# Where the sum of the gathered rows stands in each edge tile of a two-layer graph attention kernel

**Profile.** One profiled execution on the slowest core, in us unless ns is written; L12 is line 12 of the kernel. 1 busy time (PEld: TensorE's weight loads), 2 busy tenths in 40 slices (PEclk: granted clock), 3 DMA queues, 4 the chain that ended last, 5 costly groups with the idle time before them and its releaser, 6 DMA issues.

```text
span 1388.3 us, 16222 instructions
## 1 busy us (share of the span) xinstructions
PE 1039.6 (75%) x5539; PEld 859.2 (62%) x5539; DVE 946.6 (68%) x1650; ACT 563.7 (41%) x736; POOL 609.0 (44%) x581
## 2 busy tenths in 40 slices
PE   5974555555542688799999999607987998999981
PEld 5963333333321578797778787405755997888871
DVE  6649878877884798545554455564568665999993
ACT  3304333333331798300443333411054324777770
POOL 1037777777774000014777777787300000333330
PEclk9989777677785789899999999856987899999995
DMA  9956667666676850238777766858413026999986
GB/s 336 358 193 172 198 189 203 198 196 198 195 200 156 209 141 24 80 110 258 225 231 225 234 190 201 264 158 228 112 68 121 4 102 269 398 402 402 401 341 189
DMA packets 85035, 290.87 MB, mean 210 GB/s; under 512 B 15970, under 2 KB 37768, under 8 KB 84341
## 3 DMA queue, kind: packets, MB, share of 16 engines
q0 software_dynamic: 34656, 145.11, 34.9%
q1 hardware_dynamic: 46822, 130.71, 27.7%
q10 hardware_dynamic: 3488, 14.16, 2.6%
HBM read 258.31 MB, written 31.62 MB: 209 GB/s over the span
## 4 chain that ended last, share of the span: by engine, by line
PE 36%; DMA 16%; DVE 16%; POOL 15%; issue 14%; ACT 2%; SPq 0%; DVEq 0%; POOLq 0%; ACTq 0%
DMA ring_d<-table_dst,dst_i 12%; PE ps L1473 10%; PE ps L1474 10%; PE ps L1475 10%; POOL dense_logits L588 7%; POOL ring_s L577 4%; POOL ring_d L583 4%; DVE ring_s L1026 3%; PE ps L1570 2%; DVE head_sum L1042 2%; DVE ring_s L1038 1%; DVE ring_d L1068 1%; PE ps L1504 1%; PE ps L1554 1%; DMA dl_b<-dense_logits 1%
## 5 line engine op out<-in xcount | busy, mean ns | idle before, releaser
L577 POOL DMA_INDIRECT ring_s<-table_src,src_i x168 | 169.7, 1010 | 317.1 <-DVE fd_stage L950 257.0
L1533 PE MATMUL ps<-hot_s,hot_d 128*125 128x512 f16 (+1 forms) x840 | 180.2, 379 | 159.2 <-DVE hot_s L1033 159.2
L1026 DVE TENSOR_TENSOR ring_s<-ring_s,ring_d 128x776 f32<-128x776 f32 (+1 forms) x168 | 162.1, 965 | 195.3 <-DMA ring_d<-table_dst,dst_i 195.1
L1533 PEld LDWEIGHTS ps<-hot_s,hot_d 128*125 128x125 f16 x840 | 113.5, 175 | 226.1 <-DVE hot_s L1033 169.5
L588 POOL DMA_INDIRECT dense_logits<-logits,cell_i x168 | 201.6, 1200 | 55.2 <-issue 48.4
L583 POOL DMA_INDIRECT ring_d<-table_dst,dst_i x168 | 167.1, 995 | 76.4 <-issue 42.9
L705 ACT ACTIVATE hot_d<-iota_h,dst_bias 128x626 f16<-128x626 f16 x84 | 68.6, 816 | 218.1 <-PE ps L1533 218.1
L1473 PE MATMUL ps<-wp,at 128*125 128x384 f32 x300 | 107.2, 357 | 11.4 <-issue 4.4
L617 POOL COPY gather_i<-lst 128x1 int32 (+1 forms) x16 | 7.4, 464 | 238.3 <-DVE lst L1393 143.0
L1474 PE MATMUL ps<-wp,at 128*125 128x384 f32 x300 | 105.0, 350 | 0.0
L1475 PE MATMUL ps<-wp,at 128*125 128x384 f32 x300 | 104.8, 349 | 0.0
(11 more groups left out here) (253 smaller groups left out, 2316.0 us busy)
## 6 DMA issues: line engine op xcount, KB each, us to landing
eraw<-in_moe_w_dram SPq DMA_DIRECT2D x50, 768.0 KB, 6.7
raw<-in_moe_w_dram SPq DMA_DIRECT2D x44, 768.0 KB, 7.1
dense_logits<-neg ACTq DMA_DIRECT2D x1, 12288.0 KB, 43.8
mix_w<-in_qkv_wT_dram SPq DMA_DIRECT2D x18, 384.0 KB, 6.3
dl_a<-dense_logits SPq DMA_DIRECT2D x2, 2187.5 KB
dl_b<-dense_logits SPq DMA_DIRECT2D x2, 2187.5 KB
y_in<-y_rows SPq DMA_DIRECT2D x5, 672.0 KB
ring_s<-table_src,src_i POOLq DMA_INDIRECT x168, 4.2
```

The lines of the kernel that those rows point to most:

```text
L577: pool.indirect_dma_start(out=ring_s[:, j, 0:WL[l]], out_offset=None, in_=table_src[l], in_offset=bass.IndirectOffsetOnAxis(ap=src_i[:, t: ...
L1026: dve.tensor_tensor(ring_s[:, j, 0:WL[l]], ring_s[:, j, 0:WL[l]], ring_d[:, j, 0:WL[l]], ALU.add).then_inc(z_ready[l], 1)
L1533: last = pe.matmul(ps[0:P, b, o:o + s1 - s0], hot_d[:, j, c * P:(c + 1) * P], hot_s[:, j, s0:s1], start=start and (n <= 5 or n == 9), stop ...
```

**Starting point.**

| | us |
|---|---|
| median of 3 runs | 1390.19 |
| lowest and highest run | 1387.32, 1390.58 |
| the profiled execution's own time | 1390.04 |
| its span, first to last instruction | 1388.3 |
| POOL busy in the span | 609.0 (44%) |
| DVE busy in the span | 946.6 (68%) |
| PE busy in the span | 1039.6 (75%) |

**Reference program.**

```python
def gatv2(x, src, dst, Ws, bs, Wd, bd, attn):
    H, D = attn.shape                      # layer 1: 8 heads of 96; layer 2: 1 head of 768
    fs = (x @ Ws + bs).reshape(-1, H, D)
    fd = (x @ Wd + bd).reshape(-1, H, D)
    e = jax.nn.leaky_relu(fs[src] + fd[dst], 0.2)
    logits = jnp.einsum('ehd,hd->eh', e, attn)
    m = jax.ops.segment_max(logits, dst, num_segments=N)
    ex = jnp.exp(logits - m[dst])
    denom = jax.ops.segment_sum(ex, dst, num_segments=N)
    alpha = ex / denom[dst]
    out = jax.ops.segment_sum(alpha[:, :, None] * fs[src], dst, num_segments=N)
    return jax.nn.elu(out)
```

**Change tried.** In each tile DVE waits for the landing first, then does an instruction of the tile one back (`heads` in loop 1, `weigh` in loop 2), then the sum of this tile, and the `total` of the tile one back after the rest. `turn`, its semaphores and POOL's count are taken out.

```diff
-TURN_LAG = 3
...
-        edge_turn = [sem(f"edge_turn{l}") for l in range(2)]
...
                     if t + G < ET:
-                        pool.sem_inc(edge_turn[l], 1)
                         gather_src(t + G)
                         gather_dst(t + G)
...
-            def turn(l, t):
-
-                if TURN_LAG <= t < ET - G + TURN_LAG:
-                    dve.wait_ge(edge_turn[l], t - TURN_LAG + 1)
+            def landed_rows(l, t):
+
+                dve.wait_ge(gathered[t % G], gathers(l, t))
 
             def edge_sum(l, t):
 
                 j = t % G
-                dve.wait_ge(gathered[j], gathers(l, t))
                 dve.tensor_tensor(ring_s[:, j, 0:WL[l]], ring_s[:, j, 0:WL[l]], ring_d[:, j, 0:WL[l]], ALU.add).then_inc(z_ready[l], 1)
...
                 for t in range(ET):
-                    turn(0, t)
+                    landed_rows(0, t)
                     if t >= 1:
-                        total(t - 1)
+                        heads(t - 1)
                     edge_sum(0, t)
                     if t + 1 < ET:
                         hot(t + 1)
                     weigh(t)
-                    heads(t)
+                    if t >= 1:
+                        total(t - 1)
+                heads(ET - 1)
                 total(ET - 1)
...
                 for t in range(ET):
-                    turn(1, t)
+                    landed_rows(1, t)
+                    if t >= 1:
+                        weigh(t - 1)
+                    edge_sum(1, t)
                     if t >= 1:
                         total(t - 1)
-                    edge_sum(1, t)
-                    weigh(t)
                     if t >= PROJ_FROM:
                         project(t - PROJ_FROM)
+                weigh(ET - 1)
                 total(ET - 1)
```

**Estimate beforehand.** POOL's back-to-back issues bound both edge loops, with scatters lengthened by DVE's sum. Loop 1 -7 + 2 + 1 = -4 and loop 2 -4 + 2 = -2 took 1390.04 to 1384, called 1383 leaning to cheaper starts; range 1369 to 1397.

**After the run.** The edit saved 0.64% of the run time.

In 20 runs of each kernel the changed one has a median of 1380.69 us (1367.54 to 1396.95), the kernel before 1388.74 (1382.97 to 1393.56); the ratio is 0.9936 [0.9911, 0.9961], 8 to 9 us less. The forecast was 1383 and faster. The spread is new: 29 us where before had 11. The profiled execution is one of the longest of the 20, 1391.27 with a span of 1389.5 against 1388.3 before, so its trace shows the mechanism and not the gain.

The account below looks back on a forecast made before the run.

Parts of the forecast that it names:

- What lengthens the scatter: Both loops: DVE's sum shuts POOL out until 0.13 before its end; excess 19.0 us in loop 1, 10.0 in loop 2.
- The good rhythm: Loop 1, new order: scatter free, gather_src waits 0.04 on average, a turn of 3.84 us; mostly this: chance 0.52.
- The bad rhythm: Loop 1, new order: each scatter caught by the sum is put off 0.68, and the next is caught again; turn 4.48.
- The share of the bad rhythm in loop 1: One fifth of loop 1's turns, between none and three tenths; mean turn 3.97, saving 7 us over 72 turns.
- How a spell begins: Slow turns begin when `weigh` precedes gather_src, landing under 4.3 after gather_dst's start, and end with a landing over 4.92.
- Loop 2: Up to the projection: a quarter of 57 turns left to late landings, 0.10 a turn on 42, saving 4 us.
- The last tiles: Loop 2's 17 tiles with `project`: no change counted, between -3 and +3 us.
- The later `total`: `total` comes about one turn later; costs 2.0 us at loop 1's start, about 2 at loop 2's, 1.0 at loop 1's end.
- The lock held by POOL: Rival: an issue shuts the sum out for its whole length; turn 4.3, total 1405 us; chance 0.02.
- all goes: Rival: landings keep near 4.7 and all the scatter excess goes; -19 - 8 + 5, 1368 us; chance 0.13.
- even: Rival: bad rhythm in a third of the turns and the later `total` eat the gain; 1387 to 1393 us; chance 0.19.
- the bad rhythm rules: Rival: two thirds of loop 1's turns in the bad rhythm, turn 4.27, +14 us there, total 1405; chance 0.14.

Follow-up runs that it names:

- the first profile: Profiled execution of the changed kernel in the 20-run comparison with the kernel before: 1391.27 us, span 1389.5 against 1388.3.
- the second profile: Profile of the unaltered changed kernel run again beside the kernel before: span 1384.4 us; that comparison's median 1387.28 us, ratio 0.9966.

**Why the prediction was right, and where it was not.**

*`turn` is worth nothing*: right, 0.9989 [0.9968, 1.0010] for the signals alone.

*What lengthens the scatter*: right. With one operand of the sum in PSUM, at the same place and length, the scatters of loop 2 are 977 ns; with `weigh`'s in PSUM, those of loop 1 are 978. The row of loop 2's `weigh` that the prediction sets beside the rule on two SBUF inputs has only one; what bears that rule out is the issues put off under the sum.

*The good rhythm*, 3.84: 3.89 in the stretch of 17 turns, 3.88 where there is nothing else. The estimate of 0.04 on gather_src was somewhat small; it is 0.06 to 0.09 (1031 to 1056 ns for 970). *The bad rhythm*, 4.48: 4.45.

*The share of the bad rhythm in loop 1*, one fifth: 29 and 14 of 72 turns in the two profiles. This term was the weakest, and its size decides the sign of loop 1. One sign that the prediction named for being wrong, long runs of scatters of 1.6 with turns of 4.4 to 4.5, is there in the first profile. Against the kernel before, over the 72 turns the first profile lost 3.7 us, the second gained 4.9, for a forecast of -7. The break-even of 36% fits, 40% lost and 19% gained. That this share, run by run, is the new spread is likely but not shown: loop 2's order alone, with the old order in loop 1, spreads over 21 us too.

*How a spell begins* is the step that was only half right. I had it begin when `weigh` comes ahead of gather_src, "L under 4.3", an extreme landing, and had a late landing only end it. Both spells of the second profile begin as forecast, with 4.37 and 4.41. The four of the first that open out of quick turns begin with a late landing: once (5.02) its 0.39 on POOL makes the next ordinary landing early against it, three times (5.35, 5.39 and 5.20) the sum itself meets gather_src. So spells open more easily than the two extremes of the earlier trace rows let expect. That `weigh` behind the sum feeds them was seen, but not how much hangs on it: without it no turn of 72 was slow.

*Loop 2*, 0.10 a turn on 42 of 57 turns: in the two profiles of the whole change the 46 turns fell by 4.9 and 1.5 us, 0.11 and 0.03 each; alone, 0.10. The size is right in one profile of the two and in the run alone; why the other has less is not shown. The landing of 12.5 that the prediction counts here lies at 955.3, behind the 57 turns and beside the load of `b` at 952.61, not beside the mixer's weights; within them the longest traced is 7.5. *The last tiles*, left at nothing between -3 and +3: 0.3 and 2.5 less.

*The later `total`*: the step of 2.0 at loop 1's start is there at first (the first scatter of loop 1 comes at 108.4 for 106.1), but the seventh comes at 134.7 and 133.8 for 134.2: the disturbed first turns take it up, and it costs nothing that can be told. The 1.0 at loop 1's end is 1.35. In loop 1's steady turns no idle time of POOL is put to a `total`. So "leaning to the starts costing less" could have gone all the way.

*The rivals.* The lock held by POOL is excluded: the sum at 213.96 begins 0.40 into a scatter and takes its 0.95, and over the thirteen traces 1409 sums begin well inside an issue (0.1 or more from its ends) and take 0.946 to 0.969. By their times, "all goes" (1368) and "even" (1387 to 1393) look like other executions of the one kernel: 1367.54 and 1391.27 are both among the 20 runs, and 1396.95 lies on the way to "the bad rhythm rules". Only 1391.27 has a profile, so for the others that is an inference.

*The number.* That 1383 lies so close to 1380.69 is in part luck. Forecast were -4 for loop 1 and -2 for loop 2. Of the profiles, the first has +5.6 and -3.8, the second -4.0 and -4.8; the middle and the rest of the span together, for which the forecast had nothing, moved by -0.6 and +4.9. No profile was taken of an execution near the median of the 20.

What stays open: how the middle between the loops, in which nothing was edited, comes to take 216 to 222 us in the profiles; and whether the changed kernel's gain differs with chip or session at all, 0.64% in one comparison and 0.34% in the other, whose intervals overlap.

**What to carry to other kernels.**

Where GpSimd issues indirect DMAs back to back beside a VectorE chain, look at the issues' own durations: those longer than their shortest by the rest of a VectorE instruction name the culprit, and one operand of that instruction in PSUM takes the cause away, where an order of the work only moves it. An order that fits between issues holds only while nothing shifts it; test it for a second, stable rhythm, and take away what feeds that one (here the second of two shut-outs behind each other). Where executions spread wider after a change than before, read two profiles of it before believing either: here one alone gave only half of the ways in which the slow rhythm begins.

**What the runs showed that I had not expected.**

An instruction in two parts that holds DVE a little longer (0.93 for 0.87 until the next one begins) made the kernel about 4 to 8 us faster than the change alone, by ratios from comparisons made apart (0.9906 beside 0.9936 and 0.9966). That this is because only one part has two operands in SBUF fits the run with the whole vector in PSUM, which has the same turn of 3.88; a split with both parts in SBUF was not run.
